# A fused layer kernel: block scales of x move to GpSimd, attention-weight splits move later, and the engine orders change

### Which function is being tuned?

```python
xn = _layernorm(x, axis=-1)                        # x: (2, 1024, 128)
# attention
q = relu(xn @ Wq + bq); k = relu(xn @ Wk + bk); v = relu(xn @ Wv + bv)
e = einsum('bqd,bkd->bqk', q, k) / sqrt(D) - NEG * causal
e = exp(e - max(e)); attn = e / sum(e)
a = relu(einsum('bqk,bkd->bqd', attn, v) @ Wo + bo)
# feed-forward, inner size 352; both operands of each product are quantised
def fp4_quant_dequant(x):                          # blocks of 16 on the last axis
    scale = maximum(max(abs(xb)) / 6.0, 1e-12)
    idx = searchsorted(_MID, abs(xb / scale))
    return _GRID[idx] * sign(xb) * scale
gate = fp4_linear(xn, w_gate); y = fp4_linear(xn, w_up)
f = fp4_linear(silu(gate) * y, w_down)
out = x + a + f
```

### What does the change do?

Three things change. The two small operations that turn a chunk's block maxima of x into its scales (`larger`, `negative`) run on GpSimd (`x_scales`) and no longer on VectorE, and `dequantise` of x waits for both. The high and low parts of Wq, Wk and Wv are made after the first scores and no longer at the start. And the lists of all engines, with the bank order, are written in a new order. No step is added or left out otherwise. Of the lists the parts up to score(4) and the last line of TensorE are shown.

```diff
@@ -90,18 +90,18 @@
-        ("gram", 0), ("xnT", 0), ("bound", 0), ("qT", 0), ("kT", 0), ("xnT", 1), ("vT", 0), ("kT", 1), ("qT", 1),
-        ("pT0", 0), ("vo", 0), ("vT", 1), ("wgT", 0), ("pT0", 1), ("vo", 1), ("wuT", 0), ("pT0", 2), ("z", 0),
...
+        ("gram", 0), ("bound", 0), ("xnT", 0), ("kT", 0), ("qT", 0), ("xnT", 1), ("vT", 0), ("qT", 1), ("vo", 0),
+        ("kT", 1), ("pT0", 0), ("z", 0), ("vT", 1), ("wgT", 0), ("pT0", 1), ("vo", 1), ("wuT", 0), ("z", 1),
...
-    pool_lows = [("k", 0), ("q", 1), ("k", 1), ("k", 2), ("q", 2), ("q", 3), ("k", 3)]
+    pool_lows = [("k", 0), ("q", 1), ("k", 1), ("q", 2), ("k", 2), ("k", 3), ("q", 3)]
...
-    attn_highs = ['qT', 'kT', 'vT']
+    attn_highs = ['vT', 'qT', 'kT']
+    attn_lows = ['qT', 'vT', 'kT']
...
@@ -464,6 +464,8 @@
 
             def dequantise(q, j):
                 pool.wait_ge(q.rounded_done, j + 1)
+                if q is x_quant:
+                    pool.wait_ge(q.scales_done, 2 * j + 2)
                 if q is h_quant and j >= 2:
                     pool.wait_ge(bank_filled, place[("hT", j - 2)] + 1)
...
+            def x_scales(c):
+                amax, larger, inverse, negative = x_quant.stat[c]
+                pool.wait_ge(x_quant.amax_done, c + 1)
+                pool.tensor_scalar(larger, amax, TIE / 6.0, TIE * SCALE_FLOOR, ALU.mult,
+                                   ALU.max).then_inc(x_quant.scales_done, 1)
+                pool.tensor_scalar(negative, amax, -1.0 / 6.0, -SCALE_FLOOR, ALU.mult,
+                                   ALU.min).then_inc(x_quant.scales_done, 1)
...
-            low_attn("qT"); low_attn("kT"); square_biases(); low_attn("vT"); bound_scores(); normalise(w_quant, 0)
-            normalise(w_quant, 1); normalise(w_quant, 2); low_qk("k", 0); dequantise(w_quant, 0)
-            normalise(x_quant, 0); normalise(x_quant, 1); dequantise(w_quant, 1); low_qk("q", 1); low_qk("k", 1)
-            dequantise(x_quant, 0); dequantise(w_quant, 2); low_xq(0); dequantise(x_quant, 1); normalise(h_quant, 0)
...
+            square_biases(); bound_scores(); normalise(w_quant, 0); x_scales(0); normalise(w_quant, 1); x_scales(1)
+            low_qk("k", 0); normalise(x_quant, 0); low_qk("q", 1); dequantise(w_quant, 0); normalise(w_quant, 2)
+            dequantise(w_quant, 1); low_qk("k", 1); normalise(x_quant, 1); dequantise(x_quant, 0); low_attn("qT")
+            low_attn("vT"); low_attn("kT"); low_xq(0); dequantise(w_quant, 2); dequantise(x_quant, 1); x_scales(2)
+            normalise(h_quant, 0); low_xn(2); x_scales(3); normalise(x_quant, 2); normalise(x_quant, 3)
...
-            take_root(0); high_attn("qT"); high_attn("kT"); take_root(1); load_exp_table(); empty_gram()
-            scale_bias(); high_attn("vT"); empty_qkv("xnT", 0); empty_bound(); layer_norm(4); layer_norm(5)
-            layer_norm(6); layer_norm(7); empty_qkv("qT", 0); empty_qkv("kT", 0); empty_qkv("xnT", 1)
-            magic(w_quant, 0); high("kT", 0); empty_qkv("vT", 0); exp(0); empty_qkv("kT", 1); magic(w_quant, 1)
-            empty_qkv("qT", 1); exp(1); high("qT", 1); empty_p(0, 0); high("kT", 1); magic(x_quant, 0)
-            empty_qkv("vT", 1); empty_w(0); exp(2); empty_p(1, 0); exp(3); magic(w_quant, 2); empty_w(1)
...
+            take_root(0); take_root(1); empty_gram(); scale_bias(); load_exp_table(); empty_bound()
+            empty_qkv("xnT", 0); layer_norm(4); layer_norm(5); layer_norm(6); layer_norm(7); empty_qkv("kT", 0)
+            empty_qkv("qT", 0); empty_qkv("xnT", 1); high("kT", 0); empty_qkv("vT", 0); magic(w_quant, 0)
+            empty_qkv("qT", 1); exp(0); high("qT", 1); exp(1); magic(w_quant, 1); empty_qkv("kT", 1); empty_p(0, 0)
+            high("kT", 1); exp(2); empty_z(0); high_attn("vT"); magic(x_quant, 0); empty_qkv("vT", 1); empty_w(0)
+            exp(3); high("wgT", 0); high_attn("qT"); empty_p(1, 0); empty_w(1); high_attn("kT"); high("wuT", 0)
+            magic(w_quant, 2); empty_z(1); empty_p(2, 0); exp(4); empty_xq(0); empty_p(3, 0); empty_z(2)
...
-            mean_and_variance(6); mean_and_variance(7); rstd_step(0, 3); rstd_step(1, 0); rstd_step(1, 1)
-            rstd_step(0, 4); rstd_step(1, 2); rstd_finish(0); layer_norm(0); layer_norm(1); layer_norm(2)
-            layer_norm(3); rstd_step(1, 3); weight_max(0); rstd_step(1, 4); rstd_finish(1); block_scales(w_quant, 0)
-            block_inverse(w_quant, 0); max_x(0); weight_max(1); weight_max(2); block_scales(w_quant, 1)
-            block_scales(w_quant, 2); block_inverse(w_quant, 1); block_inverse(w_quant, 2); max_x(1); tile_stats(8)
-            tile_stats(9); tile_stats(10); tile_stats(11); tile_stats(12); row_max(0); add_magic(w_quant, 0)
-            tile_stats(13); take_magic(w_quant, 0); tile_stats(14); tile_stats(15); block_scales(x_quant, 0)
-            invert_sum(0); row_max(1); block_inverse(x_quant, 0); block_scales(x_quant, 1); add_magic(w_quant, 1)
-            block_inverse(x_quant, 1); take_magic(w_quant, 1); add_bo(0); invert_sum(1); row_max(2)
...
+            mean_and_variance(6); mean_and_variance(7); rstd_step(0, 3); rstd_step(0, 4); rstd_step(1, 0)
+            rstd_finish(0); rstd_step(1, 1); layer_norm(0); layer_norm(1); layer_norm(2); rstd_step(1, 2)
+            layer_norm(3); rstd_step(1, 3); weight_max(0); rstd_step(1, 4); rstd_finish(1); max_x(0)
+            block_scales(w_quant, 0); block_inverse(w_quant, 0); tile_stats(8); weight_max(1); weight_max(2)
+            block_scales(w_quant, 1); block_inverse(w_quant, 1); tile_stats(9); tile_stats(10); tile_stats(11)
+            tile_stats(12); max_x(1); row_max(0); block_scales(w_quant, 2); mean_and_variance(8)
+            mean_and_variance(9); block_inverse(x_quant, 0); block_inverse(x_quant, 1); block_inverse(w_quant, 2)
+            add_magic(w_quant, 0); row_max(1); invert_sum(0); take_magic(w_quant, 0); add_bo(0); tile_stats(13)
+            add_magic(w_quant, 1); row_max(2); take_magic(w_quant, 1); tile_stats(14); invert_sum(1)
+            mean_and_variance(10); mean_and_variance(11); mean_and_variance(12); invert_sum(2); row_max(3)
...
-            gram(); bridge(); fill_qkv("xnT", 0); keep_busy(6); sum_bound(); fill_qkv("qT", 0); fill_qkv("kT", 0)
-            fill_qkv("xnT", 1); fill_qkv("vT", 0); score(0); score(1); fill_qkv("kT", 1); fill_qkv("qT", 1)
-            turn_p(0, 0); score(2); fill_qkv("vo", 0); fill_qkv("vT", 1); fill_weights("wgT", 0); score(3)
-            turn_p(1, 0); fill_qkv("vo", 1); fill_weights("wuT", 1); turn_p(2, 0); attend(0); score(4); attend(1)
...
-            turn_p(15, 0); attend(14); turn_h(14); turn_h(15); attend(15); down(14); down(15)
+            gram(); bridge(); sum_bound(); fill_qkv("xnT", 0); keep_busy(6); fill_qkv("kT", 0); fill_qkv("qT", 0)
+            fill_qkv("xnT", 1); fill_qkv("vT", 0); score(0); fill_qkv("qT", 1); score(1); fill_qkv("vo", 0)
+            fill_qkv("kT", 1); turn_p(0, 0); score(2); score(3); attend(0); fill_qkv("vT", 1)
+            fill_weights("wgT", 0); turn_p(1, 0); fill_qkv("vo", 1); fill_weights("wuT", 1); score(4); attend(1)
+            turn_p(2, 0); fill_xq(0); turn_p(3, 0); attend(2); score(5); turn_p(4, 0); attend(3); turn_p(4, 1)
...
+            attend(13); turn_p(15, 0); attend(14); turn_h(14); down(13); turn_h(15); down(14); attend(15); down(15)
```

More of the change, by code:

```diff
@@ L92, in layer_kernel @@
     fills = [
[12 rows of a table removed]
[11 rows of a table added]
+        ("down", 13), ("hT", 15), ("down", 14), ("z", 15), ("down", 15),
     ]
@@ L114, in layer_kernel @@
     magics = [
-        ("w", 0), ("w", 1), ("x", 0), ("w", 2), ("x", 1), ("h", 0), ("x", 2), ("h", 1), ("h", 2), ("h", 3),
-        ("x", 3), ("h", 4), ("h", 5), ("h", 6), ("h", 7), ("h", 8), ("h", 9), ("h", 10), ("h", 11), ("h", 12),
+        ("w", 0), ("w", 1), ("x", 0), ("w", 2), ("x", 1), ("h", 0), ("x", 2), ("h", 1), ("h", 2), ("x", 3),
+        ("h", 3), ("h", 4), ("h", 5), ("h", 6), ("h", 7), ("h", 8), ("h", 9), ("h", 10), ("h", 11), ("h", 12),
         ("h", 13), ("h", 14), ("h", 15),
@@ L119, in layer_kernel @@
     magic_place = {key: n for n, key in enumerate(magics)}
-    highs = [("kT", 0), ("qT", 1), ("kT", 1), ("wgT", 0), ("wuT", 0), ("qT", 2), ("kT", 2), ("qT", 3), ("kT", 3)]
+    highs = [("kT", 0), ("qT", 1), ("kT", 1), ("wgT", 0), ("wuT", 0), ("qT", 2), ("kT", 2), ("kT", 3), ("qT", 3)]
     lows = []
-    pool_lows = [("k", 0), ("q", 1), ("k", 1), ("k", 2), ("q", 2), ("q", 3), ("k", 3)]
+    pool_lows = [("k", 0), ("q", 1), ("k", 1), ("q", 2), ("k", 2), ("k", 3), ("q", 3)]
     xq_lows = [c for c in range(chunks) if (c + 1) * PER_CHUNK > split_ffn_from]
-    pool_outs = [0, 1, 2, 3, 4, 5, 6, 7, 8, 11, 13, 12, 10, 9]
+    pool_outs = [0, 1, 2, 3, 4, 5, 6, 7, 8, 11, 12, 10, 13, 9]
     dve_outs = []
@@ L133, in layer_kernel @@
     split_qkv = [2, 3]
-    attn_highs = ['qT', 'kT', 'vT']
-    attn_lows = ['qT', 'kT', 'vT']
-    out_order = [0, 1, 2, 3, 4, 5, 6, 7, 8, 11, 13, 12, 10, 14, 9, 15]
+    attn_highs = ['vT', 'qT', 'kT']
```

(102 more changed lines are left out.)

38 lines of the change are left out of this document (removed), and 19 rows, old and new, of the table fills.

### Where does the old version spend its time?

The page is one execution under the profiler, slowest core; times in us unless marked ns, Lnnn a source line. Parts: engine busy times, 40 slices in busy tenths (PEclk is TensorE's granted clock), DMA queues, the critical chain, the costliest instruction groups (busy, mean ns, idle before and its releaser), DMA issues.

```text
span 101.4 us, 2231 instructions
## 1 busy us (share of the span) xinstructions
PE 94.6 (93%) x669; PEld 83.5 (82%) x669; DVE 88.5 (87%) x290; ACT 79.7 (79%) x192; POOL 64.5 (64%) x97
## 2 busy tenths in 40 slices
PE   0966999989999999999999999999999999999990
PEld 0736456569898997889899799899999999999990
DVE  1689989999989889999999899799899999989812
ACT  0778999999999999999998478477878558466560
POOL 6041886996530589999999717437845458863450
PEclk9999999999999999999999999999999999999999
DMA  2976000000000000000000100000010000100023
GB/s 66 318 168 194 14 0 0 0 3 6 0 0 0 0 0 6 0 0 0 3 0 0 44 21 0 26 26 0 26 31 2 0 26 0 52 6 0 30 77 87
DMA packets 6509, 3.12 MB, mean 31 GB/s; under 512 B 928, under 2 KB 6496, under 8 KB 6496
## 3 DMA queue, kind: packets, MB, share of 16 engines
q1 hardware_dynamic: 5424, 2.46, 8.7%
q10 hardware_dynamic: 1072, 0.51, 1.7%
HBM read 1.92 MB, written 1.05 MB: 29 GB/s over the span
## 4 chain that ended last, share of the span: by engine, by line
PE 81%; DVE 8%; POOL 5%; DMA 2%; issue 1%; ACT 1%; DVEq 0%; ACTq 0%
PE shared L1023 16%; PE shared L1148 16%; PE shared L1163 11%; PE scores L1032 4%; PE scores L1033 3%; PE scores L1034 3%; PE shared L1067 3%; PE gate L1032 3%; PE up L1032 3%; PE gate L1033 3%; PE up L1033 3%; PE up L1034 3%; PE gate L1034 3%; DMA x_sb<-in_L_attn_x_dram 2%; DVE stats L743 2%; POOL x_norm L462 2%
## 5 line engine op out<-in xcount | busy, mean ns | idle before, releaser
L462 POOL TENSOR_TENSOR h_norm<-h_sb,h_stat 128x352 f32<-128x352 f32 x15 | 11.8, 788 | 13.2 <-DVE h_stat L800 10.6
L1148 PE MATMUL shared<-v_wo,p_T 128*128 128x128 f32 x144 | 18.8, 278 | 0.2 <-DVE v_wo L867 0.2
L1148 PEld LDWEIGHTS shared<-v_wo,p_T 128*128 128x128 f32 x144 | 17.3, 192 | 0.8 <-DVE v_wo L867 0.4
L470 POOL TENSOR_TENSOR h_q<-h_round,h_stat 128x352 f32<-128x352 f32 x15 | 12.1, 805 | 3.1 <-PE shared L1023 1.6
L847 DVE TENSOR_REDUCE neg_max<-scores 128x1 f32<-128x128 f32 (+7 forms) x16 | 12.0, 751 | 1.3 <-PE scores L1118 1.2
L1163 PE MATMUL shared<-w_T,h_T 128*128 128x128 f32 (+1 forms) x96 | 13.0, 274 | 0.0
L558 ACT ACTIVATE p_T<-shared 128x512 f32<-128x512 f32 (+3 forms) x24 | 11.8, 495 | 0.9 <-PE shared L1148 0.4
L647 ACT ACTIVATE p_sb<-scores,neg_max 128x128 f32<-128x128 f32 (+7 forms) x16 | 11.9, 745 | 0.5 <-DVE neg_max L847 0.5
L1163 PEld LDWEIGHTS shared<-w_T,h_T 128*128 128x128 f32 (+1 forms) x96 | 12.1, 191 | 0.0
L1023 PE MATMUL shared<-ident,p_sb 128*128 128x128 f32 x72 | 11.5, 273 | 0.0
L558 ACT ACTIVATE h_T<-shared 128x384 f32<-128x384 f32 x16 | 7.7, 490 | 3.5 <-PE shared L1023 3.4
(11 more groups left out here) (150 smaller groups left out, 273.9 us busy)
## 6 DMA issues: line engine op xcount, KB each, us to landing
out_dram<-z_sb SPq DMA_DIRECT2D x15, 64.0 KB, 1.5
x_sb<-in_L_attn_x_dram SPq DMA_DIRECT2D x3, 256.0 KB, 3.4
w_raw<-in_L_ffn_w_down_dram SPq DMA_DIRECT2D x1, 176.0 KB, 3.0
x_sb<-in_L_attn_x_dram SPq DMA_DIRECT2D x1, 128.0 KB, 2.3
x_sb<-in_L_attn_x_dram ACTq DMA_DIRECT2D x1, 128.0 KB, 2.6
w_raw<-in_L_ffn_w_gate_dram ACTq DMA_DIRECT2D x1, 128.0 KB, 3.4
w_raw<-in_L_ffn_w_up_dram ACTq DMA_DIRECT2D x1, 128.0 KB, 3.7
wq_sb<-in_L_attn_Wq_dram SPq DMA_DIRECT2D x1, 64.0 KB, 3.3
```

The source lines that it names most:

```text
L462: pool.tensor_tensor(by_block(q.norm[j]), by_block(q.src[j]), spread(q.stat[j][2], n), ALU.mult).then_inc(q.normed_done, 1)
L470: pool.tensor_tensor(by_block(q.q[j]), by_block(q.rounded[j]), spread(q.stat[j][3], n), ALU.mult).then_inc(q.quantised_done, 1)
L1148: mm = pe.matmul(z_bank[:, :d], p_T[:, p % 2, k * P:(k + 1) * P], v_wo[:, order[p] // per_batch * per_batch + k, :d], start=(k == 0), stop ...
```

### What were the times without the change?

| | |
|---|---|
| median of 3 runs (range) | 103.32 us (103.15 to 103.44) |
| profiled execution, its own time | 103.23 us |
| span of that execution | 101.4 us |
| granted TensorE clock | 0.999 |
| TensorE busy (matmul) | 94.6 us, 93% |
| VectorE busy | 88.5 us, 87% |
| ScalarE busy | 79.7 us, 79% |
| GpSimd busy | 64.5 us, 64% |
| chain that ended last | PE 81%, DVE 8%, POOL 5%, DMA 2%, issue 1%, ACT 1% |

### Faster or slower?

New time over old: 0.992, so faster.

| | before | after |
|---|---|---|
| median, all runs | 103.3 us (22 runs, 103.07 to 105.74) | 102.82 us (22 runs, 102.28 to 103.95) |
| ratio to before, 95% interval | | 0.992 (0.989 to 0.995) |
| profiled span | 101.4 us | 100.9 us |
| first q/k/v product → score(4) starts | 9.75 → 22.47: 12.72 us | 9.65 → 21.54: 11.89 us |
| score(4) → last matmul ends | 22.47 → 99.14: 76.67 us | 21.54 → 98.35: 76.81 us |

The kernel became faster, by 0.5 us in medians and in spans. (Four of the 22 executions of either kernel take about 1.1 us more than the rest, and one of before 2.4 us more; the ratio counts before's four and none of after's, so the medians' own ratio, 102.82 / 103.3 = 0.995, tells more of the usual execution.) The difference of the spans, 0.53 us, is the sum of the rows: 0.10 us at the start, 0.83 us up to score(4), then 0.14 and 0.26 us given back.

What follows compares the result with a forecast made beforehand. TensorE almost alone was taken to bound the kernel from about 22 to 99 us, leaving gains before that and in the tail. The terms summed to 0.5 to 0.6 us off 103.32 us: 102.75 us predicted, range 101.9 to 103.9.

Steps and rivals of the forecast that it cites:

- "Some 0.5 us less": Ahead of score(4): taking the scales of x off VectorE, where one took 0.73 us beside a GpSimd product, saves some 0.5 us.
- "1.0 us less": GpSimd ahead of score(4): putting the second x_norm (half of 2.07 us) behind k_low saves 1.0 us.
- "0.9 us more": GpSimd ahead of score(4): four small scale operations, estimated from 0.19 to 0.25 us ones in the score bound, add 0.9 us.
- "Net 0.6 us less": Stretch up to score(4): 0.5 and 1.0 us less against 0.9 more; TensorE's own work allows at most about 1.5 us.
- "0.1 us" at the start: Start: making the first chunk's rstd before the steps that wait for the second root may give 0.1 us.
- TensorE stays full behind score(4) in either order: Behind score(4): from 50 us on TensorE stays full in the old or the new order; no gain or loss counted.
- "0.1 us" for three ScalarE copies in its full stretch: Around 18 to 25 us: moved attention-weight copies add 0.9 us to ScalarE, full up to 50 us; 0.1 us of it charged.
- The forecast other side: ScalarE, full from 20 to 50 us, passes on all 0.9 us of copies; TensorE never catches up: 103.9 us; slower given 0.26.
- "0.1 us" in the tail: Tail: attend(15) stands between the last two downs, so tile 9 goes out later, costing 0.1 us.

### Why the predicted time was right and several of its terms were not

The prediction was 102.75 us, in a range of 101.9 to 103.9, faster with a chance of 0.58. Measured: 102.82 us. The main cause of the gain is the order and the scales' new place together. With the scales' operations put back on VectorE in the new order the kernel took 104.09 us (ratio 1.005); in the old order with all of them on GpSimd it took 106.07 us (ratio 1.027). Neither half gains alone. The new order would put a scale operation of VectorE beside a GpSimd product twice; the move takes those two operations out of the way, worth 0.78 us up to score(4), the first of the split scores, and 0.61 us behind it. The new order in turn makes up for the 1.9 us that the four scale operations of chunks 0 and 1 cost on GpSimd: score(4) no longer waits for it. The result is that score(4) starts 0.83 us sooner after the first q/k/v product, 11.89 us in place of 12.72; 0.50 us of that is saved, and 0.33 is three transposes that moved behind it. Which steps of the new order are needed for this is open: the traces show which waits went, and the one pair of moves tried alone gained nothing.

- **"Some 0.5 us less" for the scale operation held beside a GpSimd product.** The mechanism was right, the size was not. In the new order the operation would stand beside a longer product (k_low, the low part of k, 1.27 us, and not a weight product of 0.83) and take 1.02 us, not 0.83; putting chunks 0 and 1 back on VectorE cost 0.78 us ahead of score(4), and with them the kernel took 103.6 us, ratio 0.999.
- **What the prediction had not: a second such place.** Behind score(4) the new order puts chunk 2's scales beside xn_low, the low part of the layer norm's result. Put back on VectorE, that operation took 1.21 us, and the kernel 103.45 us, ratio 0.998, with 0.61 us more behind score(4). Before had no such loss: its first scale operations of chunks 2 and 3 took 0.17 and 0.27 us. So this part of the move gains nothing over before; it only keeps the new order from losing.
- **"1.0 us less" for the normalising of x's second chunk (x_norm) behind k_low on GpSimd.** On GpSimd it takes 1.02 us out of the way of k_low, but as a gain of the kernel it failed alone. In the old order, with attend(0), the first product of p and v, also put behind score(4), it gave nothing: 103.75 us, ratio 1.003. TensorE then waited for ScalarE, and the stretch behind grew from 76.67 to 77.46 us, some 0.3 us of it by attend(0) itself. That the two steps were moved together leaves open what each does.
- **"0.9 us more" for four scale operations on GpSimd.** Mis-sized by half: they take 0.32 to 0.34 us each, with 0.08 us of gap around each, and set back the work behind them by 1.9 us. In the old order chunks 0 and 1 alone on GpSimd gave 104.06 us, ratio 1.005, and score(4) 0.65 us later. My estimate came from operations of two columns; these have 32.
- **"Net 0.6 us less".** Measured 0.83, of which 0.50 for the same work. One term was missing: GpSimd began the score bound at 9.19 us and no longer at 10.13, since ScalarE now empties the bound's sums ahead of xn_T, at 8.96 us. GpSimd's second k_low, which score(4) needs, starts 1.28 us earlier (21.14 to 19.86). Counted from start to start, that is 0.94 by the earlier bound, 1.02 by the x_norm and 1.21 by two idle waits that are gone (0.41 for the rounded k and 0.80 for the scales, where the sum had the 0.5), less 1.89 for the scale operations. TensorE did not get all of it: it then waited 0.41 us for ScalarE's copy of v.
- **"0.1 us" at the start.** 0.10 us. **TensorE stays full behind score(4) in either order.** 76.81 us against 76.67, with 0.33 us more work in it: right as a sum, but not a safe rule. With the new order up to score(4) and the old one behind, that stretch took 79.69 us, and the kernel 106.05 (ratio 1.028): the row max of tile 4 came late on VectorE, so the exponentials did, and TensorE waited 1.20 us.
- **"0.1 us" for three ScalarE copies in its full stretch.** Not resolved. With the splits of the attention weights back at the start, six of 12 runs took 102.49 to 103.1 us, as after does, and six took 103.67 to 104.14. The forecast other side, 0.9 us passed on by ScalarE, did not come.
- **"0.1 us" in the tail.** 0.26 us, by the reason given: attend(15), which makes tile 9's part of the output, stands between the last two downs (the last products of the feed-forward layer), and tile 9 goes out later. Before issued its last store alone, at 99.5 us, and it landed 1.5 us later; after issues tile 9's together with the last one, at 98.7 us, and they land 1.8 and 1.6 us later. In both kernels the last issue starts 0.36 us after the last matmul.

That the total came out at 103.32 − 0.5 is luck in part: a gain left out (0.94 us on GpSimd) and a cost taken at half its size (1.9 us) had opposite signs.

### What carries over to other kernels?

Before a small VectorE operation with one SBUF source is costed, look at what GpSimd does at that moment in the new order: its price was 0.16 us or 1.2 us by nothing but its neighbour. Look also at how its operands are laid out: the same scale operation on w and h, whose block maxima lie in groups with a gap between them, was never held (last section). The parts of this new order that were tried alone, a pair of moves and the order up to one step, gave between nothing and 2.8% slower. Cost a step by rows of the same shape, from start to start: an operation of two columns on GpSimd said 0.2 us where the one of 32 columns cost nearly 0.5 with its gaps. And when a stretch is measured up to one step, ask what work has moved across that step.
